# Idle products on TensorE in the waits behind attention, and a later start of GpSimd's first subtraction in the experts

### Which function is being tuned?

```python
x = x + xattn(ctx, layernorm(x), ...)        # 16 heads of 64
# linear attention, 16 heads of 16, M = 44 random features
z = layernorm(x)
q, k, v = heads(z @ Wq.T + bq), heads(z @ Wk.T + bk), heads(z @ Wv.T + bv)
qp = ratio * (exp(q_proj - q_diag - max_over_features(q_proj)) + EPS)
kp = ratio * (exp(k_proj - k_diag - max_over_rows_and_features(k_proj)) + EPS)
out = einsum('bhmd,bhnm,bhn->bhnd', kp.T @ v, qp, 1 / (qp @ sum(kp)))
x = x + relu((out @ Wo.T + bo) @ Wfc.T + bfc)
# experts: 8 and one shared, F = 1024, the best two of 8 weighted
z = layernorm(x)
cw = top2_weights(softmax(z @ Wg))
x = x + sum_e cw[:, e] * (silu(z @ W1[e] + b1[e]) @ W2[e] + b2[e]) + 0.1 * shared(z)
```

### What was edited?

`keep_busy` makes products whose results nobody reads, into PSUM space that is free at the time; in attention and the performer the moving operand is Wq (128x256, float32), in the experts the residual rows, and the stationary operand is the identity. They stand ahead of waits of TensorE: 2 and 9 around the last totals of attention, 6 and 2 around the performer's first transposes, 6, 5, 1, 2, 2, 2 and 3 around its later groups, 7 and 2 around the experts' first transposes. TensorE's waits for all weights of the performer, and for the two subtractions into `less`, come ahead of some of them. In the experts GpSimd's first subtraction (W1 of expert 1) waits for `zp_done` in place of `z_done`.

```diff
+def keep_busy(nc, out, stationary, moving, count):
+    for _ in range(count):
+        nc.tensor.matmul(out, stationary, moving, start=True, stop=True, skip_group_check=True)
...
# attention, TensorE, behind the loop
+            pe.wait_ge(fw.w_in, 16 * len(fw.w))
+            pe.wait_ge(kn_done, STEPS)
+            pe.wait_ge(v_kept, STEPS)
+            spare, rows_of_w = kv_ps[0][:, 0, :], fw.w["Wq"][:, 0, :]
+            keep_busy(nc, spare, ident[:], rows_of_w, 2)
             totals(NPASS - 1)
+            keep_busy(nc, spare, ident[:], rows_of_w, 9)
             project_out(NPASS - 1)
...
# performer, TensorE
+            def busy(bank, count):
+                keep_busy(nc, ps[:, bank, 0:D], ident[:], w["Wq"][:, 0, :], count)
+
+            pe.wait_ge(fw.w_in, 16 * len(w))
+            busy(7, 6)
             pe.wait_ge(z_done, 1)
...
             last.then_inc(zt_done, 1)
-            pe.wait_ge(fw.w_in, 16 * len(w))
+            busy(7, 2)
             pe.wait_ge(zt_kept, 1)
...
+            pe.wait_ge(less_done, 1)
+            busy(0, 6)
             pe.wait_ge(feats_done, 1)
...
+            pe.wait_ge(less_done, 2)
+            busy(5, 5)
             pe.wait_ge(feats_done, 2)
...
             last.then_inc(context_done, 1)
+            busy(5, 1)
             pe.wait_ge(context_kept, 1)
...
             last.then_inc(o_ready, 1)
+            busy(5, 2)
             pe.wait_ge(o_kept, 1)
...
             last.then_inc(ot_done, 1)
+            busy(5, 2)
             pe.wait_ge(ot_kept, 1)
...
             last.then_inc(ht_done, 1)
+            busy(6, 2)
             pe.wait_ge(ht_kept, 1)
...
             last.then_inc(fc_done, 1)
+            busy(6, 3)
...
# experts, GpSimd
-            pool.wait_ge(z_done, 1)
+            pool.wait_ge(zp_done, 1)
             run(pool, lo1, 1, E1, 2)
...
# experts, TensorE
+            keep_busy(nc, h_ps[:, 0, :], ident[:], x_res[:, 0, :], 7)
             pe.wait_ge(z_done, 1)
...
             last.then_inc(zt_done, 1)
+            keep_busy(nc, h_ps[:, 0, :], ident[:], x_res[:, 0, :], 2)
             pe.wait_ge(zt_kept, 1)
```

### What does the profiler show before the change?

One profiled execution on the slowest core, in us unless ns is written; L12 is line 12 of the kernel. 1 busy time (PEld: TensorE's weight loads), 2 busy tenths in 40 slices (PEclk: granted clock), 3 DMA queues, 4 the chain that ended last, 5 costly groups with the idle time before them and its releaser, 6 DMA issues. The chain is left out here.

```text
span 709.8 us, 14199 instructions
## 1 busy us (share of the span) xinstructions
PE 650.6 (92%) x5054; PEld 518.6 (73%) x5054; DVE 493.5 (70%) x977; ACT 416.5 (59%) x878; POOL 238.0 (34%) x219
## 2 busy tenths in 40 slices
PE   1899999899999999999999999999984685999997
PEld 0777776677677777767777776777763674999997
DVE  2699898866867676686767668676765624676674
ACT  3688888656566566656666565566652302674651
POOL 3534434532223343222334322322210023345540
PEclk9999999999999999999999999999996856999999
DMA  5021450100000010000000000000003004256510
GB/s 159 30 61 31 127 175 1 46 1 2 1 16 16 2 31 1 2 1 16 2 1 1 2 1 1 16 2 1 2 1 118 0 1 156 85 178 211 165 36 16
DMA packets 26130, 30.49 MB, mean 43 GB/s; under 512 B 4169, under 2 KB 23762, under 8 KB 26066
## 3 DMA queue, kind: packets, MB, share of 16 engines
q1 hardware_dynamic: 23410, 28.79, 12.8%
q10 hardware_dynamic: 2656, 0.86, 0.5%
HBM read 29.38 MB, written 0.26 MB: 42 GB/s over the span
## 5 line engine op out<-in xcount | busy, mean ns | idle before, releaser
L783 POOL TENSOR_TENSOR k_rms<-k_ss,neg_half 128x4 f32<-128x4 f32 x136 | 136.9, 1007 | 313.8 <-DVE k_ss L676 313.8
L525 ACT ACTIVATE probs<-s_ps,minus_bound 128x512 f32<-128x512 f32 x272 | 164.4, 686 | 90.4 <-PE s_ps L379 90.4
L168 PE MATMUL kv_ps<-w_quad,xn 128*128 128x512 f32 x816 | 212.2, 407 | 1.9 <-issue 1.9
L670 DVE SCALAR_TENSOR_TENSOR probs_sum<-probs,tile_mask,probs_sum 128x512 f32<-128x512 f32 x264 | 192.3, 764 | 5.2 <-ACT probs L525 4.8
L168 PEld LDWEIGHTS kv_ps<-w_quad,xn 128*128 128x128 f32 x816 | 148.2, 189 | 45.7 <-issue 6.7
L392 PE MATMUL o_ps<-probs,v 128*64 128x256 f32 x1088 | 132.6, 385 | 0.8 <-ACT probs L525 0.7
L379 PEld LDWEIGHTS s_ps<-q_parts,kt 64*128 64x128 f32 x1632 | 101.1, 185 | 36.0 <-issue 20.0
L379 PE MATMUL s_ps<-q_parts,kt 64*128 64x256 f32 x1632 | 115.0, 287 | 9.2 <-DVE kt L680 9.2
L654 DVE SCALAR_TENSOR_TENSOR kn<-k_rms,kv_ps 128x256 f32<-128x256 f32 x136 | 56.6, 416 | 67.4 <-POOL k_rms L783 66.9
L392 PEld LDWEIGHTS o_ps<-probs,v 128*64 128x64 f32 x1088 | 72.0, 136 | 41.9 <-issue 10.8
L517 ACT ACTIVATE kt<-s_ps 128x256 fp32r<-128x256 f32 x136 | 44.8, 382 | 64.2 <-PE s_ps L365 64.1
(11 more groups left out here) (179 smaller groups left out, 624.4 us busy)
## 6 DMA issues: line engine op xcount, KB each, us to landing
w_raw<-in_ffn_W SPq DMA_DIRECT2D x18, 1024.0 KB, 5.4
rows<-in_ctx SPq DMA_DIRECT2D x8, 512.0 KB, 4.1
w_raw<-in_L_xattn_Wkv SPq DMA_DIRECT2D x6, 256.0 KB, 3.1
wout<-in_L_xattn_Wout SPq DMA_DIRECT2D x4, 256.0 KB, 2.7
wq_raw<-in_L_xattn_Wq SPq DMA_DIRECT2D x3, 256.0 KB, 4.6
w_raw<-in_L_xattn_Wkv ACTq DMA_DIRECT2D x2, 256.0 KB, 6.9
wq_raw<-in_L_xattn_Wq ACTq DMA_DIRECT2D x1, 256.0 KB, 4.1
x_res<-in_x SPq DMA_DIRECT2D x1, 256.0 KB, 3.7
```

Of the source, the lines that this page charges most:

```text
L168: last = nc.tensor.matmul(out, stationary(k, s), moving(k, m), start=n == 0, stop=n == len(terms) - 1)
L525: nc.scalar.activation(probs[n % P_RING][:, :, c, :], s_ps[n % 2][c][:], ACT.Exp, bias=minus_bound[:]).then_inc(exp_done, 1)
L670: nc.vector.scalar_tensor_tensor(total, probs[n % P_RING][:, :, c, :], seen, total, ALU.mult, ALU.add).then_inc(sum_done, 1)
L783: nc.gpsimd.tensor_tensor(k_rms[n % 2][:].rearrange("p i c -> p (i c)"), k_ss[n % 2][:].rearrange("p i c -> p (i c)"), neg_half[:, 0:4], A ...
```

### How fast was the old version?

| What | Before |
|---|---|
| Median of 3 runs | 711.73 us |
| Profiled execution | 711.47 us, span 709.8 us |
| Mean granted clock of TensorE | 0.966 of 2.4 GHz |
| TensorE busy, share of the span | 92% |
| Wait ahead of the last output projection (line 411), and its 8 records | 4.53 us, 3.75 us |
| Wait ahead of the performer's transposes (line 938), and its 4 records | 3.89 us, 1.11 us |
| Wq in the performer (line 946), 8 records | 3.54 us |
| Transposes of the heads' output (line 1000), 4 records | 1.12 us |
| Wait ahead of the experts' transposes (line 1237), and its 4 records | 4.96 us, 1.11 us |
| Later expert product (line 168), 48 records, on the chain | 5.60 to 5.67 us |
| VectorE's gate chain, from the low part of the rows to `share` | 600.36 to 606.29 us |

### What happened to the run time?

Run time went down by 1.2%.

The kernel after took 703.61 us (median of 4 runs, 703.40 to 704.94) against 712.33 us for the kernel before (now 4 runs, 711.15 to 712.97): a ratio of 0.988, 95% interval 0.9864 to 0.9895, some 8.7 us faster. The profiled execution took 703.40 us with a span of 701.7 us, TensorE busy for 94% of it at a mean granted clock of 0.992.

What follows compares the result with a forecast made beforehand. After attention the kernel was taken as one chain with TensorE waiting at half clock; 5.2 + 1.6 + 4.7 + 1.7 + 1.9 less 0.6 gave 14.5 us gained. Weighed against about 702 us, it forecast 698.3 us, range 694.5 to 703.

Steps and rivals of the forecast that it cites:

- three groups of 128x256 float32 products: Last output projection, Wq and Wo, on the chain: if the clock holds, each gains about 1.75 us, 5.2 together.
- The first expert product: Start of the experts: falls from 7.89 to 5.6 us, gaining 2.2, of which VectorE's gate chain may take back 0.5.
- GpSimd's move: Experts: GpSimd's 4.51 us subtraction no longer overlaps VectorE's low part of the rows, 2.65 us to 0.7, gaining 1.9.
- The 34-column products: Performer groups of 4.91 and 7.04 us, bound partly by weight loads: given 60% of their time, gaining 4.7 us.
- The transposes behind it: Among three groups of four transposes on the chain: 0.55 us gained each, 1.6 in all.
- the 34-column doubt: The stretch of 34-column products may not hold the clock: then some 5 us of it stay, at about 702 us.
- The other way that the prediction weighed: Clock falls anyway, idle products take 0.9 us each: 18 us delay against 2 gained, about 725 us; slower given 0.03.
- the later slot: Experts: GpSimd's moved subtraction ends about 4.6 us after the rows, before the second product needs it.
- a gain of 1.7: Term of the sum for the first expert product: 2.2 us gained, of which the gate chain may take back 0.5.

### Why was the prediction right in its direction and wrong in its size?

**The main cause, outright.** The change made the kernel 8.7 us faster (712.33 to 703.61 us) because products of 256 columns in TensorE's waits, whose results nobody reads, held its granted clock at 1.00 in most of the stretch where it had fallen to 0.50. With the same idle products cut to 8 columns the clock fell and the ratio to the kernel before was 1.0000. The idle products alone took the kernel from 713.17 to 702.67 us. The kernel stayed 5 us short of the 698.3 us forecast mainly because of one GpSimd instruction, the subtraction that the same change moved: while it runs, VectorE's 128x2 negation in the gate chain doesn't finish. With that subtraction cut from 1024 columns to 8 in each half (the rest of that low part left out) the kernel took 698.49 us, a ratio of 0.9804 against the 0.988 of the full change.

**The clock and the large products: right.** The prediction gave three groups of 128x256 float32 products 5.2 us together. They fell from 3.75 to 1.97 us (last output projection), 3.54 to 1.99 (Wq) and 3.78 to 1.89 (Wo): 5.2 us. The first expert product fell from 7.89 to 5.92 us against 5.6 forecast. A kernel of two parts could have gained from either; the idle products alone gave a ratio of 0.9855, GpSimd's move alone 1.0018.

The Trainium skill has this in "TensorE: Matmul & The Clock Gate", section "HAM oscillation — how this bites in real kernels": a kernel whose product groups are short against the waits for data between them returns to the half clock again and again. The trace of before agrees: 0.50 in 540 to 550 us, around waits of 4.53 and 3.89 us, 1.00 in 555 to 560, and 0.50 again in 565 to 570, around waits of 3.32 and 2.14 us. The 34-column products are another case: there the clock was 0.50 in 575 to 580 us with TensorE busy throughout.

**The 34-column products: mis-sized.** The performer's two groups with 34 moving columns were given 60% of 4.91 and 7.04 us, a gain of 4.7. The first group, at full clock, took 2.69 us, 55%. In the second the clock fell (0.77 in 565 to 570 us, 0.55 in 570 to 575) and it took 5.54 us, so the two gained 3.7. The transposes behind it, still at half clock, took 1.06 us, where 0.55 of their 1.12 us was to be gained. The first stretch of the chain, from attention's end to the first expert product, so gained 11.05 us where these terms and the small overruns come to 12.8. The prediction had named this doubt and priced it at 5 us; it cost about 1.5.

The forecast landing so near the 698.49 us of the kernel with the short subtraction is partly luck. Its terms sum to 14.5 us, which from 711.73 us gives 697.2; the 1.1 us between was a guess at the 34-column doubt. The other way that the prediction weighed, a clock that falls all the same under idle products that delay the chain, has a slip in its sum: 18 us of delay less 2 us for GpSimd's move gives about 728 us, and not the 725 stated. No run came near it.

**GpSimd's move: the step that failed.** The prediction saw the contention, a subtraction of 4.51 us over VectorE's low part of the rows, which took 2.65 us for an expected 0.7, and counted the removal as a gain of 1.9. That gain came: the instruction took 0.69 us. But the prediction took the later slot for free, because the subtraction would end before the second expert product needs its result. It never asked which VectorE instruction would meet the subtraction there. It was the negation of the gate's top logits: 4.56 us, ending 0.01 us after the subtraction. With the subtraction at its old place it took 0.17 us, and with a short one at the new place also 0.17 us. VectorE's gate chain, which ends in `share` (the experts' weights for each row), is 6 us, and the first product 5.9, so nothing hid the delay: TensorE waited 4.42 us for `share`.

**The second price of a wait.** TensorE had no idle products in that wait. Read in slices of 1 us, the granted clock was still 1.00 up to 598 us and fell as the wait ended: 0.70 in 598 to 599 us, 0.50 in 599 to 601. So the second expert product began at half clock and cost 7.04 us on the chain (without what overlaps the group ahead) against 5.68 with the short subtraction. The stretch from the first expert product to the first W2 product so went from 14.77 to 18.92 us, where a gain of 1.7 was forecast. With the short subtraction it took 13.01 us, a gain of 1.76: that term of the sum was right but for this one instruction.

**Both places of the subtraction cost about the same.** With the subtraction back at its old place beside the idle products, the kernel took 702.67 us (700.74 to 703.88), which overlaps the 703.40 to 704.94 of the full change. There it holds up the rows' low part (2.96 us), TensorE waits 2.66 us, the clock is 0.50 in 590 to 595 us, and the first product takes 8.41 us. The change traded one blocked instruction for another.

**The mechanism.** In four kernels the blocked VectorE instruction ended just behind GpSimd's subtraction: the negation 0.01 us (the full change) and 0.03 us (the move alone) behind it, the rows' low part, 0.69 us long when free, 0.56 us (the kernel before) and 0.55 us (the idle products alone). VectorE instructions reading PSUM were not blocked: with the idle products alone a copy of 0.69 us, and with the move alone two MAX8 of 0.38 us together, ran under it. The order counted too: later in the full change a VectorE subtraction of 2.28 us that began first, at 615.59 us, stretched the GpSimd one of 616.74 us to 5.61 us, where the one that began first took 4.62. And blocking costs only on the chain: there, GpSimd's next subtraction, at 601.46 us, stretched a VectorE one from 1.23 to 5.50 us, and TensorE did not wait.

The Trainium skill, "SBUF — State Buffer", section "Who interferes with whom", says that VectorE and GpSimd share a pair of SBUF ports as an exclusive lock, held for a whole instruction by whoever issues first; that a VectorE instruction with two SBUF inputs needs it against a GpSimd one that reads SBUF, that `tensor_scalar` may take it, and that one with at most one SBUF input, outside the two-port modes, does not contend. The traces agree in every instruction named here. That it is this port, and not another resource of the two engines, no run here separates.

### What carries over to other kernels?

Filling a wait of TensorE with wide products paid here where the wait had let the clock fall (10.5 us for the idle products alone): read the granted clock in each stretch, and count for each wait both its length and the products behind it at half clock. Before moving a long GpSimd instruction, list what VectorE issues in the new window with its operands in SBUF: even an instruction of two elements per partition took 4.56 us beside one of 4.62. That the subtraction's own result was in time (at 592.78 us, with the product ahead of its use running to 593.88) said nothing of that.

### What did the runs show of the hardware that was not expected?

A TENSOR_SCALAR of 128x2 elements took 0.17 us beside a short GpSimd subtraction and 4.56 and 3.90 us beside one of some 4.6 us. And with the idle products but without GpSimd's move, 1.06 us of eight-column products and a wait of 2.66 us on TensorE, with a granted clock of 0.99 in the 5 us stretch ahead, were followed by 5 us at 0.50, so that the product behind took 8.41 us for 5.92: the wait cost about as much again in clock as in length. The full change has the same eight-column products with a wait of 0.40 us behind them, and there the clock stayed at 1.00.
